# One set of moments for two layer norms in a row, and another place for ScalarE's attention work

## The edit

Two layer norms in a row are one scaling: with v the variance of a row, the first leaves a row of mean 0 and variance v/(v+eps), and both together scale by the inverse root of v(1+eps)+eps*eps. `mix` now takes one set of moments of the loaded rows, one inverse root, and one scaling into the rows that are sent. GpSimd makes its root between its two sets of four sends, VectorE scales before it works out the places, and the loads of later rows wait for that one scaling. In `edges` ScalarE's `attend` stands ahead of `hots_of_more`.

```diff
@@ edges, ScalarE
+                attend(t, n)
                 if not isinstance(c, int) or c + 2 < NC:
                     hots_of_more(c + 2, (b + 2) % 4, regs)
-                attend(t, n)
@@ mix, SyncE
-                    after(sp, xn1_ready, g - 1)
+                    after(sp, xn_ready, g - 1)
@@ mix, GpSimd
-            def inverse_root(g, n):
+            def inverse_root(g):
-                pool.wait_ge(mv_ready, g * 2 + n + 1)
+                pool.wait_ge(mv_ready, g + 1)
                 pool.sem_inc(T.passed, 1)
-                pool.tensor_scalar(var[:, n], mv[:, n, :, 1], EPS, None, ALU.add).then_inc(var_ready, 1)
-                pool.wait_ge(var_ready, g * 2 + n + 1)
-                pool.tensor_tensor(rstd[:, n], var[:, n], half[:], ALU.pow).then_inc(rstd_ready, 1)
+                pool.tensor_scalar(var[:], mv[:, :, 1], 1.0 + EPS, EPS * EPS, ALU.mult, ALU.add).then_inc(var_ready, 1)
+                pool.wait_ge(var_ready, g + 1)
+                pool.tensor_tensor(rstd[:], var[:], half[:], ALU.pow).then_inc(rstd_ready, 1)
...
             def step(g, b, u):
-                for n in range(2):
-                    if has(g, 1):
-                        inverse_root(g - 1, n)
-                    if has(g, 3):
-                        send(g - 3, (b + 1) % 4, n)
+                if has(g, 3):
+                    send(g - 3, (b + 1) % 4, 0)
+                if has(g, 1):
+                    inverse_root(g - 1)
+                if has(g, 3):
+                    send(g - 3, (b + 1) % 4, 1)
@@ mix, VectorE
                 if has(g, 1):
                     d = 1 - c
                     dve.wait_ge(acts_in[d], (g - 1 - d) * (NACT // 2) + NACT)
-                    moments(g - 1, 0, x1[:, d])
+                    moments(g - 1, x1[:, d])
                 if has(g, 2):
                     pick_experts(g - 2, c)
                 if has(g, 1):
-                    normalize(g - 1, 0, xn1, x1[:, d], xn1_ready)
-                    dve.wait_ge(xn1_ready, g)
-                    moments(g - 1, 1, xn1)
+                    after(dve, rows_gone, g - 3)
+                    normalize(g - 1, xn[:, (b + 3) % 4, :, 0:D], x1[:, d])
                 if has(g, 2):
                     places(g - 2, (b + 2) % 4)
-                if has(g, 1):
-                    after(dve, rows_gone, g - 3)
-                    normalize(g - 1, 1, xn[:, (b + 3) % 4, :, 0:D], xn1, xn_ready)
```

More of the change, by code:

```diff
@@ L1532, in mix @@
         x1 = sb("x1", [R, 2, S, D])
[L1533 to L1537, removed]
+        stats = sb("stats", [R, S, 6])
+        mv = sb("mv", [R, S, 2])
+        var = sb("var", [R, S])
+        rstd = sb("rstd", [R, S])
         xn = sb("xn", [R, 4, S, LW])
@@ L1570, in mix @@
         stats_ready, mv_ready, var_ready, rstd_ready = sem("stats_ready"), sem("mv_ready"), sem("var_ready"), sem("rstd_ready")
-        xn1_ready, xn_ready = sem("xn1_ready"), sem("xn_ready")
+        xn_ready = sem("xn_ready")
         xn_turned, xhT_ready, logit_mm, raw_ready = sem("xn_turned"), sem("xhT_ready"), sem("logit_mm"), sem("raw_ready")
@@ L1738, in _, with moments, normalize @@
             dve.wait_ge(consts_ready, 1)
-            def moments(g, n, rows):
+            def moments(g, rows):
                 for s in range(S):
-                    last = dve.bn_stats(stats[:, n, s], rows[:, s])
+                    last = dve.bn_stats(stats[:, s], rows[:, s])
                 last.then_inc(stats_ready, 1)
-                dve.wait_ge(stats_ready, g * 2 + n + 1)
+                dve.wait_ge(stats_ready, g + 1)
                 dve.sem_inc(T.passed, 1)
                 for s in range(S):
-                    last = dve.bn_aggr(mv[:, n, s], stats[:, n, s])
+                    last = dve.bn_aggr(mv[:, s], stats[:, s])
                 last.then_inc(mv_ready, 1)
-            def normalize(g, n, out, rows, ready):
-                dve.wait_ge(rstd_ready, g * 2 + n + 1)
+            def normalize(g, out, rows):
+                dve.wait_ge(rstd_ready, g + 1)
                 for s in range(S):
-                    last = dve.tensor_scalar(out[:, s], rows[:, s], mv[:, n, s, 0:1], rstd[:, n, s:s + 1], ALU.subtract, ALU.mult)
-                last.then_inc(ready, 1)
+                    last = dve.tensor_scalar(out[:, s], rows[:, s], mv[:, s, 0:1], rstd[:, s:s + 1], ALU.subtract, ALU.mult)
+                last.then_inc(xn_ready, 1)
             def pick_experts(g, c):
```

## What the kernel has to compute

```python
def _layernorm(x, axis=-1, eps=1e-05):
    m = jnp.mean(x, axis=axis, keepdims=True)
    v = jnp.var(x, axis=axis, keepdims=True)
    return (x - m) / jnp.sqrt(v + eps)
...
xn = _layernorm(x, axis=-1)
x = x + _L0_gnn_ref(xn, ...) + _L0_mix_ref(xn[None], ...)[0]
x = x + _L0_ffn_ref(_layernorm(x, axis=-1)[None], ...)[0]
...
# in _L0_ffn_ref, x is already normalized once
mu = jnp.mean(x, axis=-1, keepdims=True)
var = jnp.mean(jnp.square(x - mu), axis=-1, keepdims=True)
xn = (x - mu) * jax.lax.rsqrt(var + EPS) * gamma + beta
logits = jnp.einsum('bsd,de->bse', xn, Wr) + br
top_vals, top_idx = jax.lax.top_k(logits, K)
```

## The kernel as it stood

| | before |
|---|---|
| time, median of 3 (lowest to highest) | 6189.92 us (6187.65 to 6190.9) |
| the profiled execution: time, span | 6191.58 us, 6189.5 us |
| busy: PE, DVE, ACT, POOL | 83%, 63%, 43%, 43% of the span |
| score stage (`edges`), about | 730 to 3200 us |
| mixing stage (`mix`), about | 4905 to 5305 us |
| mean granted TensorE clock | 0.915, in the mixing stage 0.50 |

### Its profile

The page is one execution under the profiler, slowest core; times in us unless marked ns, Lnnn a source line. Parts: engine busy times, 40 slices in busy tenths (PEclk is TensorE's granted clock), DMA queues, the critical chain, the costliest instruction groups (busy, mean ns, idle before and its releaser), DMA issues. The chain is left out here.

```text
span 6189.5 us, 119151 instructions
## 1 busy us (share of the span) xinstructions
PE 5156.4 (83%) x26902; PEld 4165.8 (67%) x26903; DVE 3884.6 (63%) x15383; ACT 2679.5 (43%) x5162; POOL 2662.3 (43%) x2192
## 2 busy tenths in 40 slices
PE   8994888888899999999947787889989544499996
PEld 5553777777778877888836676677777444366664
DVE  4553888778777887787746566666767466333332
ACT  2221444444444544455547676666666211122221
POOL 0001788888778888878700000000000177444443
PEclk9997999999999999999979999999999655699998
DMA  4446999999999999999977766666666433344445
GB/s 130 126 122 192 273 283 282 282 285 287 281 279 287 287 282 280 285 282 286 282 195 168 166 158 151 150 147 153 147 147 142 136 97 95 107 84 79 80 84 130
DMA packets 948770, 1193.28 MB, mean 193 GB/s; under 512 B 314225, under 2 KB 772095, under 8 KB 948317
## 3 DMA queue, kind: packets, MB, share of 16 engines
q1 hardware_dynamic: 488664, 666.37, 39.8%
q0 software_dynamic: 413376, 464.45, 30.1%
q10 hardware_dynamic: 46532, 60.64, 3.3%
HBM read 848.44 MB, written 353.57 MB: 194 GB/s over the span
## 5 line engine op out<-in xcount | busy, mean ns | idle before, releaser
L770 POOL DMA_INDIRECT sc_src_p<-rows_table,sc_src_i x1600 | 1996.3, 1248 | 499.3 <-issue 454.1
L1490 PE MATMUL ag_part<-ag_rows,ag_hot 125*128 125x256 f32 x4752 | 1163.5, 398 | 244.3 <-DVE ag_hot L1379 242.7
L1490 PEld LDWEIGHTS ag_part<-ag_rows,ag_hot 125*128 125x128 f32 x4752 | 908.0, 197 | 433.0 <-DVE ag_hot L1379 315.0
L959 PE MATMUL sc_zt<-sc_src_p,all_ident 125*125 125x256 f32 x3200 | 796.0, 393 | 142.1 <-DMA sc_src_p<-rows_table,sc_src_i 141.8
L815 ACT ACTIVATE sc_z<-sc_zt 125x1024 f32<-125x1024 f32 x400 | 409.7, 1024 | 1141.6 <-PE sc_zt L959 1133.7
L884 PE MATMUL sc_zt<-ed_pt,sc_hot_first 128*125 x3200 | 788.6, 390 | 59.9 <-DVE sc_z L1055 31.5
L1055 DVE SCALAR_TENSOR_TENSOR sc_z<-sc_zt,sc_z 125x1024 f32<-125x1024 f32 x400 | 489.1, 1223 | 505.0 <-ACT sc_z L815 500.5
L959 PEld LDWEIGHTS sc_zt<-sc_src_p,all_ident 125*125 125x125 f32 x3200 | 607.1, 193 | 282.4 <-DMA sc_src_p<-rows_table,sc_src_i 190.6
L1623 POOL IOTA mx_eight_i<- 125x32 int32 x1 | 0.2, 168 | 1769.1 <-POOLq L67 1769.1
L884 PEld LDWEIGHTS sc_zt<-ed_pt,sc_hot_first 128*125 128x125 f32 x3200 | 591.9, 192 | 148.3 <-issue 70.0
L1455 ACT ACTIVATE ag_rows<-ag_rows,ag_att 125x256 f32<-125x256 f32 x1600 | 660.1, 495 | 18.5
(11 more groups left out here) (243 smaller groups left out, 7070.4 us busy)
## 6 DMA issues: line engine op xcount, KB each, us to landing
spill<-sc_src_p SPq DMA_DIRECT2D x400, 448.0 KB
ag_rows<-spill SPq DMA_DIRECT2D x200, 896.0 KB
sc_dst_b<-dst_flat SPq DMA_DIRECT2D x400, 125.0 KB
ag_low_b<-low_flat SPq DMA_DIRECT2D x200, 250.0 KB, 6.5
ex_x<-lists SPq DMA_DIRECT2D x52, 520.0 KB
sc_src_p<-rows_table,sc_src_i POOLq DMA_INDIRECT x1600
rows_table<-pj_proj ACTq DMA_DIRECT2D x25, 896.0 KB
spill<-sc_src_p SPq DMA_DIRECT2D x400, 52.0 KB
```

The lines of the kernel that those rows point to most:

```text
L770: pool.indirect_dma_start(out=src_p[:, b, j].rearrange("p a d -> p (a d)"), out_offset=None, in_=T.rows_table.rearrange("n a d -> n (a d)" ...
L959: mm = pe.matmul(zt[0:R, b % 2, j, :], T.ident[0:R, 0:R], src_p[:, b, j, 0, :], start=False, stop=False, skip_group_check=True)
L1490: mm = pe.matmul(part[k][:, 0:D], hot[k][:, t], rows[:, b, k * J + t], start=t == 0, stop=t == J - 1)
```

## Expected

The prediction took POOL as the limit of the mixing stage: 2.7 us x 25 groups = 67 us, plus 5 us in the filling of the pipeline, so 6190 - 67 - 5 = 6118 us, range 6102 to 6138 us.

## Timing with the edit

Change in run time: -1.2%.

The changed kernel takes 6116.3 us (median of 4 runs, 6111.77 to 6118.48), against 6188.78 us before (6185.08 to 6190.9): ratio 0.9883, 95% interval 0.9865 to 0.9900, 72 us less. The profiled execution took 6115.42 us, its span is 6113.3 us.

A forecast was written before the change was run, and what follows sets the result against it.

The forecast's parts named there:

- the chain from group to group: Mixing stage, DVE: normalized rows to logits 6.5 us, picking and ranks 4.6 us, closing in about 11.2 us, under POOL's time.
- the filling of the pipeline: Start of the mixing stage, where no sends stand in the way: a few us more gained, counted as 5 us.
- POOL is its limit: Mixing stage: POOL alone needs about 13.3 us a group after the change, against 16.0 us before.
- The size: Mixing stage: one root (1.35 us) and a 1.4 us wait go from POOL; 2.7 us x 25 groups = 67 us.
- The slots for the sends: Mixing stage: slots are ready some 2.5 us before the sends need them.
- strongest way to the other side: Mixing stage: sends, root, scaling, logits, picking run in sequence, 18 us a group, kernel about 6240 us; slower given 0.02.
- The wait of 1.4 us: Mixing stage, before: POOL's wait per group for DVE's second moments, added to its work to make 16 us; the change removes it.
- ScalarE's order in the score stage: Score stage: moves at most 1.5 us of work ahead once in eight chunks; counted as nothing, within 5 us.

## Afterwards

### Why the prediction was right, and where a step was not

The prediction was 6118 us; 6116.3 us was measured. The main cause: one scaling, one set of moments and one root fewer shortened the chain from group to group in the mixing stage from 16.1 to about 11 us. That is less than POOL's own work, so POOL's eight sends and one root, 13.36 us a group, are what is left, and the stage is 75 us shorter. That the total came within 2 us is in part luck: the groups gave 2 us less and the filling of the pipeline 5 us more than was counted, and the two profiled executions are 76 us apart where the medians are 72. Point by point:

- **All of the gain comes from the mixing stage, and after the change POOL is its limit. Right; this is the main cause.** Before, a group took 16.1 us in the mixing stage, and now it takes 13.36 us, which is what POOL's eight sends and one root fill with no wait; first send to last send fell from 395.0 to 330.0 us. With one more root of a constant a group on POOL, read by nobody, the changed kernel took 6151.7 us, 31 to 35 us more, and a group 14.77 us. The change to the mixing stage alone gave a ratio of 0.9881 of the kernel before, the whole change 0.9883.
- **The size: POOL needs about 13.3 us, 2.7 us less, x 25 = 67 us. Right.** 65.0 us from first to last send. The saving is 2.75 us a group, but not in all 25: the last step between groups, where POOL has almost nothing but sends, took 11.9 us before and after.
- **The filling of the pipeline gives a few us more, counted as 5. Mis-sized.** It gave 10.2 us: from the first root to the first send 26.2 us before and 16.0 us after. With no sends in the way, the first two groups' transposes start at 4914.54 and 4929.65 us before and at 4908.22 and 4919.20 us after, 15.1 and 11.0 us apart. From the first root to the first transposes it was 7.5 us before and 2.6 us after. There the shorter chain pays in full.
- **The chain from group to group takes about 11.2 us after, less than POOL. Right.** 11.0 us between those first two groups, and 13.36 less DVE's wait of 2.5 us for the root, 10.9 us, later on. With the removed scaling and moments put back on data nobody uses, in DVE's wait for the logits, the kernel took 6114.1 us, ratio 0.9869 (0.9852 to 0.9887), so DVE's 3.4 us of saved work bring nothing as work. Between picking and scaling, on the chain, the same work took 6138.7 us and 14.1 to 14.2 us a group.
- **The slots for the sends (each row's place in the lists) are 2.5 us early. Right:** 2.8 us, written at 5106.2 and used at 5109.0 us. The forecast's strongest way to the other side, all steps of a group one after the other in 18 us, needed this lead to be missing.
- **The wait of 1.4 us was read as a part of POOL's bound before ("POOL has nearly no slack there"). This step failed, and the sum did not notice.** Before the change the pace came from the dependence of group on group: scaling, logits, picking, the first scaling, its moments, the second root, and again scaling. The 1.4 us were POOL's slack under it. With a third root of 1.3 us put just ahead of that wait the kernel before took 6190.9 us, ratio 0.9992 (0.9983 to 1.0002), and the wait fell from 21.8 to 0.8 us in 256 us. In the kernel before each step of that dependence starts within 0.3 us of the end of the one ahead of it, and one round takes 16 us. The true account is: the chain went from 16.1 to about 11 us, 5 us a group, and POOL, which had needed about 14.7 us and now needs 13.36, took back 2.4 of them. Fewer sends on POOL alone would, by this, only have lengthened its wait; that was not run. The forecast came out right because the limit after was right, and the time before was known.
- **ScalarE's order in the score stage brings nothing, within 5 us. Right.** Alone it gave a ratio of 0.9998 (0.9989 to 1.0008); that stage runs at a DMA share of 1.00 or 1.01 with the change and without it.

The Trainium skill, Perfetto Trace Analysis, section "Identifying the Most-Contended Engine", says to find the engine with the highest occupancy and optimize it first. Before the change POOL was the busiest of DVE, ScalarE and POOL in the mixing stage (284.8 of 395 us, DVE 245.9), and 1.3 us more a group on it cost nothing that could be measured: there the busiest engine was not the limit, and the measurement decides. After the change the rule and the runs agree.

### What to carry to other kernels

A wait on the busiest engine can be its slack under somebody's chain: then work taken off that engine, other than what is itself a step of the chain, should gain nothing until the chain is shorter (here only the other side was run: work added to it cost nothing), and a shorter chain gains only down to the engine's own work. So work out both, for before and for after, and take the larger of each. To find out which one rules, put an unread instruction into the engine's wait: if it costs nothing, the engine was following. And moving the same work from a chain into a wait is as good as removing it, as long as the wait is long enough. The first groups of a pipeline, where an engine has no work yet, show the chain alone.

### What the runs showed of the hardware

DVE's scalings and copies can be longer beside POOL's sends. In the kernel before, the two sets of four scalings of a group took 1.37 and 1.38 us in the first groups, ahead of all sends, and 1.63 (1.48 to 1.78) and 1.82 us on average from 5000 to 5256 us; that is 0.7 of the 1.0 us between the 15.1 us of the first groups and the 16.1 us of the later ones. Durations of one scaling in the changed kernel (min, median, max in ns, and first and last start, by the view of one tile):

```profile
L1754 DVE TENSOR_SCALAR mx_xn<-mx_x,mx_mv,mx_rstd x100: 394/410/799, 4906.7 to 5224.4; 125x256 f32<-125x256 f32 x100
```

and two of the small copies behind it, in the group shown above:

```profile
5105.03 0.16 DVE L1794 COPY mx_xn<-mx_gate 125x4 f32<-125x4 f32 x1
5105.10 0.57 DVE L1795 COPY mx_xn<-mx_top_f 125x4 f32<-125x4 f32 x1
```

Both stand beside the send of 5104.50 to 5105.70 us, and only the second waits, until 5105.67 us, nearly the send's end. The Trainium skill, SBUF — State Buffer, section "Who interferes with whom", has DVE's copies and scalings in a two-port mode and GpSimd share a pair of ports, of which whoever comes first holds it to the end. The 0.57 us copy fits that, the 0.16 us copy does not. What tells them apart is how far the send has come: in the mixing stage of the changed kernel 49 scalings and copies begin in the first 0.53 us of a send of some 1.2 us, and all take their usual time; of the 69 that begin later, from 0.57 us on, 68 last to about the send's end. So here a send holds DVE up in its second half only, and the measurement decides. In the changed kernel DVE's wait for the root hides the collisions; that they cost time on the chain before is worked out from the durations and was not tried by itself.

The first send behind a root takes longer than the others: 1.27 to 1.30 us against 1.19, which is why the mean of a send fell from 1.220 to 1.200 us when a group had one root and not two. And a collision can make POOL's instruction the longer one. With the second root added to the changed kernel, that root and not a send runs beside DVE's scalings: the scalings then take 408 ns in the median and 415 at most, and it is the root that is long, 1.237 us on average against 1.044 us for the same root ahead of the wait in the kernel before. With DVE's work put back on the chain the root beside it takes 1.22 us as well. So what was added in the run with the second root is 1.41 us a group, a little more than the 1.3 to 1.35 us that were expected.
